# Place-ordered rows, the down product ahead of its slot, and late maxima sent straight into the blocks, in a four-layer residual kernel

### What does this kernel compute?

```python
x = x + _L0_cond_ref(x, zX, zY, zR)        # diffusion with reflected edges plus x(1-x)
# L1: eight gated experts and a shared one, all of them on all tokens (D=128, F=512)
g = einsum('bsd,edf->ebsf', x, Wg); u = einsum('bsd,edf->ebsf', x, Wu)
expert_outs = einsum('ebsf,efd->ebsd', silu(g) * u, Wd)
x = x + (1 - sg) * einsum('be,ebsd->bsd', probs, expert_outs) + sg * (silu(x @ Sg) * (x @ Su)) @ Sd
# L2: low-rank update chosen by language_ids
x = x + einsum('bsr,bdr->bsd', einsum('bsd,brd->bsr', x, A[ids]), Bm[ids]) + emb[ids][:, None, :]
# L3: attention of seq2 (the side input) over seq1 (x), 16 heads of 8, plus each query's own key
query = seq2 + b_self; key = concatenate([seq1 + b_prev, seq2 + b_self], 1)
score_prev = where(mask, einsum('bhqd,bhkd->bhqk', q, k[:, :, :l1]) * SCALE, -inf)
score_self = (q * k[:, :, l1:]).sum(-1, keepdims=True) * SCALE
weights = softmax(concatenate([score_prev, score_self], -1))
attn = einsum('bhqk,bhkd->bhqd', weights[..., :-1], v[:, :, :l1]) + weights[..., -1:] * v[:, :, l1:]
x = x + attn.transpose(0, 2, 1, 3).reshape(b, l2, 128) @ Wo + bo
```

### Which lines change?

The rows of queries and keys in DRAM are ordered by group member of the split first (high, high or low), then row, then head place, by another order of the columns of the projection weights; a store of one part is then 128 rows one behind the other, and a block load takes every fourth row and partition. The stores of the high part are issued as soon as it is rounded. In a slot the down product comes first, three slots behind instead of two. At the start of the tail the query and mask loads of batches 12 and 13 are issued ahead of pair 3. The late scores come half a step later, the late turns go to the next step and into a free quarter of `tp_ps`, and late maxima are sent from `max_rows` straight into the blocks, without DRAM. There are eight warm products instead of four.

```diff
--- before.py
+++ after.py
@@ -38,9 +38,9 @@
 PBUF = 3
 
 
-WARM_PRODUCTS = 4
+WARM_PRODUCTS = 8
 AHEAD = 3
-LAG = 2
+LAG = 3
 
 
 
@@ -56,8 +56,8 @@
 
 
 LATE_FINISH = {(0, 0): "lora_a", (0, 1): "lora_b", (1, 1): "key", (2, 0): "value", (2, 1): "x_natural"}
-LATE_SCORES = {(4 + 2 * n + i // 2, i % 2): (B - TB + n, i) for n in range(TB) for i in range(GI)}
-LATE_TURN = {6 + 2 * n: B - TB + n for n in range(TB)}
+LATE_SCORES = {divmod(9 + n * GI + i, 2): (B - TB + n, i) for n in range(TB) for i in range(GI)}
+LATE_TURN = {7 + 2 * n: B - TB + n for n in range(TB)}
 
 
 def steps_at(t, k):
@@ -357,23 +357,24 @@
                 sp.wait_ge(mix_ready, min(f + 2, NT))
                 sp.dma_start(side_in[:], blockwise(a["fside_BxSxS_0"][TB * f:TB * f + TB])).then_inc(side_loaded, 16)
 
-            def store_rows(dst, f, places):
-
-                of_place = dst.rearrange("(j s r) i n -> j s (r i) n", j=GJ, s=3)
-                tok = slice(f * N, f * N + N)
+            def store_rows(dst, f, places, n_rounded, n_drained):
+
+                tok, rows = slice(f * N, f * N + N), DH * GJ
                 his, lo = places
+                sp.wait_ge(aux_rounded, n_rounded)
                 for s in his:
-                    sp.dma_start(of_place[:, s, :, tok], rows_hi[:].bitcast(F32)).then_inc(rows_stored, 16)
-                sp.dma_start(of_place[:, lo, :, tok], rows_lo[:].bitcast(F32)).then_inc(rows_stored, 16)
+                    sp.dma_start(dst[s * rows:(s + 1) * rows, :, tok].rearrange("q i n -> (q i) n"), rows_hi[:].bitcast(F32))\
+                        .then_inc(rows_stored, 16)
+                sp.wait_ge(aux_drained, n_drained)
+                sp.dma_start(dst[lo * rows:(lo + 1) * rows, :, tok].rearrange("q i n -> (q i) n"), rows_lo[:].bitcast(F32))\
+                    .then_inc(rows_stored, 16)
 
             def stores_of(kind, f, b):
                 n = NTH[kind, f, b]
                 if kind == "query":
-                    sp.wait_ge(aux_drained, n + 1)
-                    store_rows(q_rows, f, Q_SLOTS)
+                    store_rows(q_rows, f, Q_SLOTS, NTH_ROUNDED[kind, f, b] + 1, n + 1)
                 elif kind == "key":
-                    sp.wait_ge(aux_drained, n + 1)
-                    store_rows(k_rows, f, K_SLOTS)
+                    store_rows(k_rows, f, K_SLOTS, NTH_ROUNDED[kind, f, b] + 1, n + 1)
                 elif kind == "natural":
                     sp.wait_ge(aux_drained, n + 1)
                     if f < NT - 1:
@@ -386,26 +387,36 @@
                     sp.wait_ge(aux_drained, n + 1)
                     sp.dma_start(blockwise(x3_d[TB * f:TB * f + TB]), x3_t[:]).then_inc(x3_stored, 16)
 
-            def load_keys(b):
+            def load_queries(b):
 
                 n, tok = b % 2, slice(b * S, b * S + S)
-                sp.wait_ge(rows_stored, rows_count("key", b // TB))
+                sp.wait_ge(rows_stored, rows_count("query", b // TB))
                 if b < 2:
                     sp.wait_ge(mask_stored, 16)
                     sp.wait_ge(keys_cleared, b + 1)
                     sp.wait_ge(queries_set, b + 1)
                 else:
                     sp.wait_ge(s_written, GI * (b - 1))
-                for j in range(GJ):
-                    r = slice(3 * DH * j, 3 * DH * (j + 1))
-                    sp.dma_start(k_blk[n][r, :, j].bitcast(F32), k_rows[r, :, tok]).then_inc(keys_loaded[n], 16)
                 sp.dma_start(k_blk[n][ROW_MASK:ROW_MASK + 1].rearrange("p i j s -> p (i j) s").bitcast(F32),
                              mask_row[b].unsqueeze(0).unsqueeze(0).to_broadcast([1, H, S])).then_inc(keys_loaded[n], 16)
                 sp.dma_start(q_pl[n][0:ROW_MASK].bitcast(F32), q_rows[:, :, tok]).then_inc(keys_loaded[n], 16)
 
+            def load_blocks(b):
+
+                n, tok = b % 2, slice(b * S, b * S + S)
+                sp.wait_ge(rows_stored, rows_count("key", b // TB))
+                for j in range(GJ):
+                    sp.dma_start(k_blk[n][j:ROW_MASK:GJ, :, j].bitcast(F32), k_rows[j:ROW_MASK:GJ, :, tok])\
+                        .then_inc(keys_loaded[n], 16)
+
+            def load_keys(b):
+                load_queries(b)
+                load_blocks(b)
+
             def store_max(b):
                 sp.wait_ge(max_copied, b + 1)
-                sp.dma_start(max_d[:, :, b * S:b * S + S], max_rows[b % 2][:]).then_inc(max_stored[b % 2], 16)
+                sp.dma_start(max_d[:, :, b * S:b * S + S].rearrange("c h s -> (c h) s"), max_rows[b % 2][:])\
+                    .then_inc(max_stored[b % 2], 16)
 
             def load_pair(p):
 
@@ -414,8 +425,8 @@
                 if p >= PBUF:
                     sp.wait_ge(st_written, GI * PAIR * (p - PBUF + 1))
                 for j in range(GJ):
-                    r = slice(3 * DH * j, 3 * DH * (j + 1))
-                    sp.dma_start(q_blocks[n][r, :, j].bitcast(F32), q_rows[r, :, tok]).then_inc(pair_loaded[n], 16)
+                    sp.dma_start(q_blocks[n][j:ROW_MASK:GJ, :, j].bitcast(F32), q_rows[j:ROW_MASK:GJ, :, tok])\
+                        .then_inc(pair_loaded[n], 16)
                 sp.dma_start(k_plain[n][0:ROW_MASK].bitcast(F32), k_rows[:, :, tok]).then_inc(pair_loaded[n], 16)
 
             def load_maxima(p):
@@ -426,12 +437,12 @@
                 sp.dma_start(q_blocks[n][ROW_MAX:ROW_MAX + 2].rearrange("p i j n -> p (i j) n").bitcast(F32),
                              max_d[:, :, tok]).then_inc(max_loaded[n], 16)
 
-            def load_late_max(b):
+            def place_max(b):
 
                 n, half = b // PAIR % PBUF, slice(b % PAIR * S, (b % PAIR + 1) * S)
-                sp.wait_ge(max_stored[b % 2], 16 * (b // 2 + 1))
+                sp.wait_ge(max_copied, b + 1)
                 sp.dma_start(q_blocks[n][ROW_MAX:ROW_MAX + 2, :, :, half].rearrange("p i j n -> p (i j) n").bitcast(F32),
-                             max_d[:, :, b * S:b * S + S]).then_inc(late_max[b - (B - TB)], 16)
+                             max_rows[b % 2][:]).then_inc(late_max[b - (B - TB)], 16)
 
             def store_out(p):
                 sp.wait_ge(out_ready, p * PAIR + PAIR)
@@ -508,11 +519,13 @@
                 if turned is not None:
                     store_max(turned)
             done = TB * (NT - 1)
+            load_queries(done)
+            load_queries(done + 1)
             load_pair(3)
             load_maxima(3)
             stores_of("key", NT - 1, 0)
-            load_keys(done)
-            load_keys(done + 1)
+            load_blocks(done)
+            load_blocks(done + 1)
             load_pair(4)
             load_maxima(4)
             store_out(0)
@@ -520,20 +533,16 @@
             load_maxima(5)
             store_out(1)
             load_keys(done + 2)
-            store_max(done)
             load_pair(6)
-            load_late_max(done)
+            place_max(done)
             store_out(2)
             load_keys(done + 3)
-            store_max(done + 1)
             load_pair(7)
-            load_late_max(done + 1)
+            place_max(done + 1)
             store_out(3)
-            store_max(done + 2)
-            load_late_max(done + 2)
+            place_max(done + 2)
             store_out(4)
-            store_max(done + 3)
-            load_late_max(done + 3)
+            place_max(done + 3)
             for p in range(5, NP):
                 store_out(p)
             sp.wait_ge(out_stored, 16 * NP)
@@ -607,14 +616,13 @@
                     wait(pe, max_copied, max(b - 1, 0) if i < 2 else b)
                 else:
                     pe.wait_ge(aux_drained, len(ORDER))
-                    wait(pe, max_copied, b - 1 if i < 1 else b)
                 mm(bank[:], q_pl[b % 2][0:ROW_MASK + 1, i], k_blk[b % 2][0:ROW_MASK + 1, i], start=True, stop=True)\
                     .then_inc(s_written, 1)
 
             def turn_max(b, done, bank):
 
                 pe.wait_ge(max_split, b + 1)
-                pe.wait_ge(max_done, done)
+                wait(pe, max_done, done)
                 turn(bank[0:2 * H, 0:S], neg_split[b % 2][:].rearrange("p c h -> p (c h)"), ident).then_inc(max_turned, 1)
 
             def gate_product(t, k):
@@ -659,6 +667,8 @@
             gate_product(0, 1)
             for t in range(NT):
                 for k in range(SLOTS):
+                    if t * SLOTS + k >= LAG:
+                        down_product(t * SLOTS + k - LAG)
                     if t or k > 1:
                         gate_product(t, k)
                     up_product(t, k)
@@ -671,8 +681,6 @@
                         if step[0] == "bias":
                             pe.wait_ge(small_loaded, 16 * N_SMALL)
                         aux_step(*step)
-                    if t * SLOTS + k >= LAG:
-                        down_product(t * SLOTS + k - LAG)
                     scored = score_at(t, k)
                     if scored is not None:
                         scores(*scored, s_ps)
@@ -725,20 +733,19 @@
 
```

(40 more changed lines are left out.)

### What does the profiler show before the change?

The page is one execution under the profiler, slowest core; times in us unless marked ns, Lnnn a source line. Parts: engine busy times, 40 slices in busy tenths (PEclk is TensorE's granted clock), DMA queues, the critical chain, the costliest instruction groups (busy, mean ns, idle before and its releaser), DMA issues.

```text
span 468.0 us, 7124 instructions
## 1 busy us (share of the span) xinstructions
PE 422.5 (90%) x2310; PEld 330.2 (71%) x2310; DVE 331.0 (71%) x577; ACT 263.4 (56%) x485; POOL 175.4 (37%) x221
## 2 busy tenths in 40 slices
PE   5898699999999999999999999999987988287795
PEld 2776588786788877878888788787866856165573
DVE  5378967567796879777969886766874856156664
ACT  2476576665556546556465556555542576245672
POOL 3477655659321234233323322222634350011110
PEclk9699999999999999999999999999997999769998
DMA  5333234300012430000233200012763223244510
GB/s 161 90 91 100 81 91 143 99 7 0 23 59 63 127 100 24 4 1 24 72 112 95 69 1 25 1 30 77 205 195 100 73 69 96 72 142 134 152 43 24
DMA packets 50752, 35.98 MB, mean 77 GB/s; under 512 B 4728, under 2 KB 45212, under 8 KB 50716
## 3 DMA queue, kind: packets, MB, share of 16 engines
q1 hardware_dynamic: 50284, 35.44, 25.9%
q10 hardware_dynamic: 432, 0.10, 0.1%
HBM read 25.45 MB, written 10.07 MB: 76 GB/s over the span
## 4 chain that ended last, share of the span: by engine, by line
PE 58%; DMA 12%; DVE 10%; SPq 8%; ACT 5%; issue 4%; POOL 2%; ACTq 0%; DVEq 0%
PE acc_ps L547 5%; PE g_ps L547 5%; PE g_ps L548 5%; PE g_ps L549 5%; PE acc_ps L548 5%; PE acc_ps L549 5%; PE u_ps L549 5%; PE u_ps L547 5%; PE u_ps L548 5%; DMA k_rows<-rows_lo 4%; DVE u_ps L1025 4%; DMA q_pl<-q_rows 3%; SPq L401 3%; DVE act_lo L1029 3%; ACT act_hi L809 3%
## 5 line engine op out<-in xcount | busy, mean ns | idle before, releaser
L809 ACT ACTIVATE act_hi<-u_ps 128x512 fp32r<-128x512 f32 x144 | 86.2, 599 | 101.8 <-DVE u_ps L1025 101.1
L1029 DVE TENSOR_TENSOR act_lo<-u_ps,act_hi 128x512 fp32r<-128x512 f32 x144 | 98.8, 686 | 43.6 <-ACT act_hi L809 41.7
L1025 DVE TENSOR_TENSOR u_ps<-act_p,u_ps 128x512 f32<-128x512 f32 x144 | 99.4, 690 | 22.2 <-ACT act_p L804 17.9
L804 ACT ACTIVATE act_p<-g_ps 128x512 f32<-128x512 f32 x144 | 86.0, 597 | 43.5 <-PE g_ps L549 43.0
L1196 POOL TENSOR_TENSOR xg_lo<-xg,xg_hi 128x512 fp32r<-128x512 f32 x35 | 45.7, 1305 | 136.2 <-ACT xg_hi L815 136.2
L547 PE MATMUL acc_ps<-act_hi,w_split 128*128 128x512 f32 x144 | 61.1, 424 | 3.7 <-DVE act_lo L1029 3.1
L547 PE MATMUL g_ps<-x_hi,w_split 128*128 128x512 f32 x144 | 57.5, 399 | 1.4 <-DVE x_lo L1053 1.4
L548 PE MATMUL g_ps<-x_lo,w_split 128*128 128x512 f32 x144 | 57.1, 396 | 0.0
L547 PE MATMUL u_ps<-xg_hi,w_split 128*128 128x512 f32 x144 | 56.9, 395 | 0.2 <-issue 0.2
L549 PE MATMUL g_ps<-x_hi,w_split 128*128 128x512 f32 x144 | 57.0, 396 | 0.0
L549 PE MATMUL u_ps<-xg_hi,w_split 128*128 128x512 f32 x144 | 56.6, 393 | 0.0
(11 more groups left out here) (154 smaller groups left out, 659.5 us busy)
## 6 DMA issues: line engine op xcount, KB each, us to landing
k_blk<-k_rows SPq DMA_DIRECT2D x64, 48.0 KB
q_pl<-q_rows SPq DMA_DIRECT2D x16, 192.0 KB
q_blocks<-q_rows SPq DMA_DIRECT2D x32, 96.0 KB
k_plain<-k_rows SPq DMA_DIRECT2D x8, 384.0 KB
w_raw<-in_L_cond_Wg SPq DMA_DIRECT2D x8, 256.0 KB, 2.7
w_raw<-in_L_cond_Wu SPq DMA_DIRECT2D x8, 256.0 KB, 2.7
w_raw<-in_L_cond_Wd SPq DMA_DIRECT2D x8, 256.0 KB, 2.9
q_rows<-rows_hi SPq DMA_DIRECT2D x8, 256.0 KB
```

The source lines that it names most:

```text
L804: activation(act_p[m % 2][:], g_ps[m % 2][:], ACT.Silu).then_inc(silu_done, 1)
L809: activation(act_hi[m % 3][:], u_ps[m % 3][:], ACT.Identity).then_inc(act_hi_done, 1)
L1025: tt(u_ps[m % 3][:], act_p[m % 2][:], u_ps[m % 3][:], ALU.mult).then_inc(prod_done, 1)
L1029: tt(act_lo[m % 3][:], u_ps[m % 3][:], act_hi[m % 3][:].bitcast(F32), ALU.subtract).then_inc(act_lo_done, 1)
```

### What were the times without the change?

| what | value |
|---|---|
| time, median of 3 runs | 469.47 us (469.02 to 472.84) |
| profiled execution: time, span | 469.79 us, 468.0 us |
| busy: PE, DVE, ACT, POOL | 422.5, 331.0, 263.4, 175.4 us |
| granted TensorE clock, 12 to 24 us | 0.63 (PE busy 10.43 us of 12) |
| granted clock, 111 to 281 us | 1.00 (PE busy 167.87 us of 170) |
| granted clock, 281 to 366 us | 0.96 (PE busy 79.78 us of 85) |
| granted clock, 400 to 420 us | 0.66 (PE busy 9.66 us of 20) |
| granted clock, 420 to 440 us | 1.00 (PE busy 14.38 us of 20) |
| chain that ended last, by engine | PE 58%; DMA 12%; DVE 10%; SPq 8%; ACT 5%; issue 4%; POOL 2% |

### What was predicted before the run?

TensorE was taken to bound the four token passes and to wait for keys in the tail. 469.5 us less 14 (tail), 7 (last pass's query store) and 2 (warm products) gave about 447 us, range 438 to 456.

### Faster or slower?

The edit saved 4.1% of the run time.

The kernel after took 451.49 us (median of 4 executions, 447.12 to 452.24) against 469.25 us before. The ratio is 0.9589, 95% interval 0.9508 to 0.967: 17.8 us less. The forecast was 447 us, 438 to 456.

A forecast was written before the change was run, and what follows sets the result against it.

The forecast's parts named there:

- the store of the rows: Tail: the last keys' store uses about four of sixteen DMA engines; 128 rows in one run should use all.
- The way to a slower kernel: Tail: block loads of every fourth partition cost twice the issue time, adding some 22 us, about 472 us; slower 0.04.
- The size of the tail: The tail, from 383 us, gains 14 us, from the series of block loads and not from TensorE.
- the loads put ahead: Tail: mask and query loads ahead of the block loads take another 1 to 2 us off.
- 3 for the half clock: Tail: most of the half-clock stretch behind the first late score's wait, 400 to 420 us, goes, 3 us.
- the 13 that it speaks of: Tail: savings from store, loads ahead and half clock, given as 13 us, not all of which stay.
- the copied maxima: Tail: TensorE's waits for them, 4.0 us in three, go; direct placing saves one transfer of about 2 us.
- the 3 us of the store: Tail: the store of the last keys falls from 10.17 us on the chain to an estimated 3 us.
- SyncE's issues would bind again in the tail: Tail: SyncE's block-load series, from about 396 us, ends near 429, and batch 15's scores wait for it again.
- Pass 3: Last pass: the four-engine query store's wait of 5.0 us and the half clock behind it go, 7 us gained.
- the new slot: Token passes: the lag of three gives under 1 us.
- The 2 us of the warm products: Kernel start: four more warm products keep the clock up from 12 to 24 us, 2 us gained.

### Why was the prediction right in its sum, and where its terms missed?

**The main cause is the store of the rows.** The prediction said that the stores used about four of sixteen DMA engines, because their outermost dimension was the four places, and that 128 rows in one run would use all. This held. With the new order of rows alone, put into the kernel before, the time was 452.05 us, against 451.49 us for the whole change and 469.5 us before. In that kernel the last keys' stores run at 0.87 of the DMA engines' time and up to 377 GB/s instead of 0.25 and about 100 GB/s, in packets of the same size and time (2048 bytes, 84 and 86 ns), and stay on the chain for 3.15 us instead of 10.17 us. With the old rows put back into the kernel after it took 461.85 us. The Trainium skill, DMA: Bandwidth & Descriptors, section Why a DMA increments its semaphore by 16 and not by 1, states the rule: a transfer runs on the largest number of engines up to 16 that divides the outermost dimension of both its sides. By that rule the store has four engines before and sixteen after; the trace agrees, with a busy share of 0.25, four of sixteen, from 396.5 to 403.3 us before. The way to a slower kernel that the prediction named, block loads of every fourth partition at twice the issue time, did not come: they took SyncE 0.76 us on average, and 0.77 us before. (It put that case at 472 us; its own 22 us on top of 447 make 469.)

**The size of the tail missed.** The prediction had 3 us for the store and a tail 14 us shorter. The terms that it names, 7 us for the store, 1 to 2 for the loads put ahead and 3 for the half clock, make 11 to 12 us and not the 13 that it speaks of, and it says that not all of them stay, so the 14 do not follow from them. The tail became 9.9 us shorter. The terms at its start held: TensorE's wait before the first score of batch 12 (the first late score) fell from 10.34 to 1.73 us, the granted clock from 400 to 420 us was 1.00 instead of 0.66, and from the landing of the store to that score it took 4.9 us instead of 6.6 us, the 1 to 2 us of the loads put ahead. TensorE no longer waited for the copied maxima in the tail (4.0 us before), and no transfer of a maximum is on the chain.

**The step that missed in the tail is the 3 us of the store.** It took 5.13 us: the change puts four query and mask loads ahead of the load of pair 3, which is then still moving its 768 KB when the store is issued (pair 3 issued from 380.35 us, store from 385.01 us), whereas with the new rows alone pair 3 had been moved before it and the store took 3.15 us. After 385.0 us 0.43 MB of pair 3 still went through, the last at 387.7 us, with the engines busy at 0.98 from 385 to 388 us. That this sharing made the store longer is read from these traces and was not tried by itself; the prediction had left it out. For the high part, stored as soon as it is rounded, nothing was gained here: it was ready at 383.99 us and the low part at 384.77 us, but SyncE came to the store only at 385.01 us.

**That SyncE's issues would bind again in the tail held.** The prediction said that TensorE would wait again for the keys of batch 15. After, TensorE waits 2.56 us for batch 14 and 3.27 us for batch 15, with half clock behind the second (granted clock 0.89 from 420 to 435 us). The issues from the first block load to that score took 33.6 us, close to the 33 us forecast. With the keys of these two batches issued by GpSimd instead, about 6 us earlier and with the same bytes, both waits were gone, and the tail behind the first late score was 50.04 us long instead of 54.43 us. But a trace of the kernel after with four warm products instead of eight, SyncE issuing as before, had 51.39 us there, so only a part of these 4.4 us is shown to be due to the issues.

**Pass 3 missed by its size, and the cause was in another term.** The prediction gave the last pass, measured here from the start of the side work for tile 3 to the tail, 7 us, from the query store of the same form: a wait of 5.0 us and half clock behind it. The wait and the half clock did go (granted clock 1.00 from 281 to 359 us, 0.96 before), and with the new rows alone the pass was 8.6 us shorter. With the whole change it is only 5.0 us shorter, since the new slot takes 4.1 us of it back.

**The failed step is the new slot.** The prediction gave the lag of three and the down product at the front of the slot a gain of under 1 us. They cost 7.9 us: with the old slot put back the kernel took 443.56 us against 451.49 us, and 6.1 us of this are found in the stages. The down product used to stand between the transpose of a maximum and the next score, and hid ScalarE's copy of the maximum, which reads the bank that the score then writes. Moved to the front, it leaves TensorE waiting 0.45 us with a slow first matmul behind it, 0.69 us nine times. Lag and place were put back together, so which share is the lag's is open. I had looked at what the down product waits for and not at what waited behind it.

**The 2 us of the warm products are not shown in the time.** The clock did what was said: 1.00 from 12 to 24 us instead of 0.63. The profiled execution began tile 1 3.3 us earlier than before, but on average over four traces each with four and with eight warm products the gain was 1.7 us at that mark, where traces with the same number differ by up to 1.7 us, and 1.0 us one tile later. In the profiled execution of the kernel after the clock fell behind the wait at the start of tile 1 (0.86 from 48 to 60 us, 1.00 with four). With four instead of eight in the kernel after the time was 450.05 us, not longer than its 451.49 us.

**What is left of the sum.** The new rows alone and the whole change take the same time, 452.05 and 451.49 us. The early issues, the later scores, the directly placed maxima and the warm products are together worth 8.5 us on top of the rows (443.56 us with the old slot), and the new slot takes 7.9 us of it back. The early issues by themselves, in the kernel before, brought 10.0 us (459.48 us), a part of which the rows bring too. The new rows and all parts but the slot gained 26 us, where the forecast had 23; the slot, which it had as a small gain, then cost 7.9 us. These two misses have opposite signs, and that the time came within 4.5 us of the forecast is in part luck.

### What carries over to other kernels?

Look at the DMA share while a transfer is on the chain: a steady two tenths with nothing else running says that it runs on few engines, and reordering the data so that its outermost dimension is large can be worth more than scheduling around it: here 17.4 us against 10.0 us for an earlier order of issues. Before moving a product on the engine that bounds the kernel, list what other engines do in its shadow; a copy of 0.27 us that was hidden came back as 0.69 us, nine times. Two parts of a change that remove the same wait do not add: take each alone from before, and each away from after.

### What did the runs show that I had not expected?

- Half clock ahead of a wait can be paid out of that wait: in the trace with four warm products instead of eight the clock fell behind the wait for batch 14 (the score at 414.44 us; the transposed maximum behind it took 0.41 us instead of 0.27 us), and TensorE then waited only 0.49 us instead of 3.27 us for batch 15. Not all of this is the clock's: 1.2 us of it come from SyncE, whose issue of the mask load of batch 15 took 1.76 us in the kernel after and 0.54 us here. These are single traces.
- The same kernel start differed by 1.4 us between traces: with eight warm products tile 1 began between 52.91 and 54.34 us, in kernels that differ before it in nothing but the slot. A stage's difference of 1 or 2 us between two single traces therefore shows little.
- Issuing loads from GpSimd in the tail raised its busy time from 400 to 420 us from 3.96 to 11.20 us, and it became late with work for TensorE (1.40 and 1.22 us).
